# The order of the weight copies, the products and a table load in an expert loop of mixture-of-experts plus linear attention

**Profiler page.** How to read it: one execution, slowest core, us unless ns; L and a number is a source line. 1 busy time by engine, 2 the same in 40 slices (tenths; PEclk the granted TensorE clock), 3 DMA queues, 4 the chain that set the end, 5 groups by cost and what they waited for, 6 DMA issues and landing times.

```text
span 915.4 us, 18199 instructions
## 1 busy us (share of the span) xinstructions
PE 687.7 (75%) x4346; PEld 565.7 (62%) x4346; DVE 668.4 (73%) x1796; ACT 401.0 (44%) x1115; POOL 632.0 (69%) x516
## 2 busy tenths in 40 slices
PE   1335454507878878967878788799999999999996
PEld 1224352206767777857768687567777676777774
DVE  5889899923555555645546556499989999999995
ACT  2768683304566656745566657422112122111210
POOL 0277777777777777168888888888887888888200
PEclk9999999857999998979999999899999999999998
DMA  8622345415656665457767777533233343323200
GB/s 294 252 93 108 129 158 180 151 59 157 201 175 204 203 191 171 159 133 169 156 140 175 174 165 169 129 49 61 72 60 70 68 88 64 61 69 57 40 26 24
DMA packets 121751, 116.82 MB, mean 128 GB/s; under 512 B 16400, under 2 KB 104944, under 8 KB 121584
## 3 DMA queue, kind: packets, MB, share of 16 engines
q1 hardware_dynamic: 79728, 78.62, 27.8%
q0 software_dynamic: 41984, 37.78, 19.7%
HBM read 59.52 MB, written 56.82 MB: 127 GB/s over the span
## 4 chain that ended last, share of the span: by engine, by line
POOL 42%; PE 17%; issue 16%; DVE 12%; ACTq 5%; DMA 2%; ACT 2%; SPq 2%; DVEq 1%; POOLq 0%
POOL xres L449 25%; POOL expert_rows L424 14%; ACTq L248 4%; DVE xr L1232 3%; POOL W L445 3%; DVE xr L1239 3%; PE ob L739 3%; PE ob L827 2%; PE kvb L730 2%; PE bank L730 2%; PE bank L791 1%; PE bank L785 1%; PE bank L802 1%; DMA xin<-expert_rows 1%; PE ob L814 1%
## 5 line engine op out<-in xcount | busy, mean ns | idle before, releaser
L449 POOL DMA_INDIRECT xres<-expert_out,gidx x192 | 309.1, 1610 | 83.7 <-issue 57.9
L424 POOL DMA_INDIRECT expert_rows<-xr,sidx x256 | 251.2, 981 | 118.4 <-issue 80.9
L1163 DVE TENSOR_SCALAR lin<-bank 128x256 f32<-128x256 f32 x160 | 68.0, 425 | 126.8 <-PE bank L730 107.8
L719 PE MATMUL bank<-cst,xin 128*128 128x128 f32 x320 | 69.1, 300 | 80.8 <-issue 38.2
L739 PE MATMUL ob<-wslot,hid 128*128 128x128 f32 x640 | 109.6, 296 | 20.3 <-DVE hid L1171 18.3
L544 ACT ACTIVATE xT<-bank 128x256 f32<-128x256 f32 x160 | 63.6, 397 | 123.6 <-issue 64.7
L1155 DVE COPY wslot<-W 128x384 f32 x240 | 85.0, 382 | 39.2 <-PE ob L739 34.5
L730 PE MATMUL kvb<-xT,wslot 128*128 128x128 f32 x640 | 107.5, 294 | 1.9 <-ACT wslot L538 0.6
L739 PEld LDWEIGHTS ob<-wslot,hid 128*128 128x128 f32 x640 | 87.8, 199 | 33.7 <-DVE hid L1171 32.8
L730 PE MATMUL bank<-xT,wslot 128*128 128x128 f32 x640 | 103.2, 286 | 0.0
L805 PE MATMUL bank<-xr,cst 128*128 128x512 f32 x192 | 98.7, 610 | 3.7 <-DVE xr L1215 3.7
(11 more groups left out here) (164 smaller groups left out, 1285.7 us busy)
## 6 DMA issues: line engine op xcount, KB each, us to landing
xin<-expert_rows SPq DMA_DIRECT2D x320, 80.0 KB
expert_out<-yo SPq DMA_DIRECT2D x20, 512.0 KB
expert_out<-goh SPq DMA_DIRECT2D x20, 512.0 KB
W<-weights SPq DMA_DIRECT2D x1, 6144.0 KB, 18.7
expert_rows<-zeros SPq DMA_DIRECT2D x66, 80.0 KB, 17.9
spill<-xc SPq DMA_DIRECT2D x16, 320.0 KB, 2.2
expert_rows<-xr,sidx POOLq DMA_INDIRECT x256, 2.3
xc<-spill SPq DMA_DIRECT2D x16, 256.0 KB, 3.1
```

The costliest lines, as they stand in the source:

```text
L424: pool.indirect_dma_start(out=xs[g][:, :], out_offset=bass.IndirectOffsetOnAxis(ap=sidx[:, n:n + 1], axis=0), in_=row(s * TPS + t, 0, ROW) ...
L449: pool.indirect_dma_start(out=xres[:, (s * TPS + t) * E:(s * TPS + t + 1) * E], out_offset=None, in_=yd[g][:, :], in_offset=where, compute ...
L719: m = pe.transpose(XTB[q % 2][:, h * P:(h + 1) * P], xin[q][:, h * ROW:h * ROW + E], ident)
L1163: TS(lin[u][:], LNB[u][:, 0:2 * FT], 1.0 - LIMIT, 1.0 + LIMIT, ALU.max, ALU.min).then_inc(lin_ready, 1)
```

**Starting point.**

| | us |
|---|---|
| median of 3 runs | 919.03 (918.37 to 919.33) |
| the profiled execution | 917.32 |
| its span | 915.4 |
| PE / PEld / DVE / ACT / POOL busy | 687.7 / 565.7 / 668.4 / 401.0 / 632.0 |

**Task.**

```python
def _swiglu(h):
    glu = jnp.minimum(h[..., ::2], LIMIT)
    lin = jnp.clip(h[..., 1::2], -LIMIT, LIMIT)
    return glu * jax.nn.sigmoid(ALPHA * glu) * (lin + 1.0)
...
t = _rmsnorm(x, norm_scale)
g = t @ gate_w.T + gate_b
...
vals, idx = jax.lax.top_k(gf, K)
w = jax.nn.softmax(vals, axis=-1)
combine = jnp.zeros((T, E), dtype=tf.dtype).at[jnp.arange(T)[:, None], idx].add(w)
h1 = jnp.einsum('th,efh->tef', tf, w1) + b1
h = _swiglu(h1)
hw = h * combine[:, :, None]
out = jnp.einsum('tef,ehf->th', hw, w2) + combine @ b2
return x + out.reshape(B, S, H)
...
xn = _layernorm(x, axis=-1)
x = x + _L0_attn_ref(xn, L0_attn_W_qkv, L0_attn_W_out) + _L0_ffn_ref(xn, ...)
```

**Patch.** DVE copies both weights of every step, not of the even steps alone, and ACT's copy for the odd steps, its semaphore and its table of experts (`seconds`) are gone. In a DVE step the copies come behind `hid`, where they stood between `lin` and `hid`. On PE `down` of two steps before stands in front of `up`, and on ACT `rows_out` in front of `swish`.

```diff
--- before.py
+++ after.py
@@ -206,7 +206,7 @@
         pads_done = [sem(f"pads_done{g}") for g in range(GROUPS)]
         dummy_done, part_step = sems("dummy_done part_step")
         xs_loaded = [sem(f"xs_loaded{q}") for q in range(BODY)]
-        ft_done, xT_ready, w_ready, w2nd_ready, g_done, l_done = sems("ft_done xT_ready w_ready w2nd_ready g_done l_done")
+        ft_done, xT_ready, w_ready, g_done, l_done = sems("ft_done xT_ready w_ready g_done l_done")
         lin_ready, silu_ready = sems("lin_ready silu_ready")
         h_ready, y_done, y_ready = sems("h_ready y_done y_ready")
         y_stored = [sem(f"y_stored{b}") for b in range(2)]
@@ -532,11 +532,6 @@
             act.wait_ge(b1_in, 16)
             act.wait_ge(tabs_ready, GROUPS)
 
-            def weights_in(n, q, e):
-
-                act.wait_ge(y_done, since(n, BUFS - 1))
-                act.activation(wslot[q % BUFS][:, WROW:], W[:, ds(e * WROW, WROW)], ACT.Copy).then_inc(w2nd_ready, 1)
-
             def rows_in(n, q):
 
                 act.wait_ge(ft_done, n + 1)
@@ -562,10 +557,6 @@
 
                 return table(etab[0:1, ds(n * 2, 2 * count)], mybir.EngineType.Activation, NE - 1)
 
-            def seconds(n, count):
-
-                return table(etab[0:1, ds(n * 2 + 3, 4 * count - 3, 4)], mybir.EngineType.Activation, NE - 1)
-
             def buffer_free(g, i, q):
                 return i * 16 + 16 * (g * BODIES + 1) if q % BUFS == 0 else None
 
@@ -573,16 +564,13 @@
 
                 n = i * BODY + g * NT
                 out = experts(n, BODY)
-                second = seconds(n + 2 * AHEAD, BODY // 2 - (AHEAD // 2 if last else 0))
                 for q in range(BODY):
                     if not last or q < BODY - AHEAD:
                         rows_in(n + (q + AHEAD), q + AHEAD)
-                    swish(n + q, q)
                     if not first or q >= AHEAD:
                         r = q - AHEAD
                         rows_out(n + r, r % BODY, out[2 * q:2 * q + 2], buffer_free(g, i if r >= 0 else i - 1, r % BODY))
-                    if q % 2 and (not last or q < BODY - AHEAD):
-                        weights_in(n + (q + AHEAD), q + AHEAD, second[q // 2])
+                    swish(n + q, q)
                 if last:
                     out = experts(n + BODY, AHEAD)
                     for r in range(BODY - AHEAD, BODY):
@@ -590,7 +578,6 @@
                         rows_out(n + r, r, out[2 * q:2 * q + 2], buffer_free(g, i, r))
 
             for g in range(GROUPS):
-                weights_in(g * NT + 1, 1, seconds(g * NT + AHEAD, 1)[0])
                 for q in range(AHEAD):
                     rows_in(g * NT + q, q)
                 tiles(g, 0, first=True)
@@ -719,11 +706,9 @@
                     m = pe.transpose(XTB[q % 2][:, h * P:(h + 1) * P], xin[q][:, h * ROW:h * ROW + E], ident)
                 m.then_inc(ft_done, 1)
 
-            def up(n, q, second):
+            def up(n, q):
                 pe.wait_ge(xT_ready, ready(n))
                 pe.wait_ge(w_ready, n + 1)
-                if q % 2:
-                    pe.wait_ge(w2nd_ready, second)
                 for c, (B, emptied, done) in enumerate(((GLB, silu_ready, g_done), (LNB, lin_ready, l_done))):
                     pe.wait_ge(emptied, since(n, 1))
                     for h in range(2):
@@ -746,9 +731,9 @@
                 for q in range(BODY):
                     if not last or q < BODY - AHEAD:
                         turn(n + (q + AHEAD), (q + AHEAD) % BODY, i * 32 + 32 * (g * BODIES + (q + AHEAD) // BODY + 1))
-                    up(n + q, q, i * (BODY // 2) + (g * NT + q + 1) // 2)
                     if not first or q >= AHEAD:
                         down(n + (q - AHEAD), (q - AHEAD) % BODY)
+                    up(n + q, q)
 
             for g in range(GROUPS):
                 for q in range(AHEAD):
@@ -1173,7 +1158,7 @@
             def experts(n, count):
 
                 at = table(etab[0:1, ds(n * 2, 2 * count)], mybir.EngineType.DVE, NE - 1)
-                return [at[2 * i:2 * i + (1 if i % 2 else 2)] for i in range(count)]
+                return [at[2 * i:2 * i + 2] for i in range(count)]
 
             def tiles(g, i, first=False, last=False):
 
@@ -1181,10 +1166,10 @@
                 at = experts(n + 2 * AHEAD, BODY - AHEAD if last else BODY)
                 for q in range(BODY):
                     up(n + q, q)
+                    if not first or q:
+                        hidden(n + (q - 1), (q - 1) % BODY)
                     if not last or q < BODY - AHEAD:
                         weights_in(n + (q + AHEAD), q + AHEAD, at[q])
-                    if not first or q:
-                        hidden(n + (q - 1), (q - 1) % BODY)
 
             for g in range(GROUPS):
                 at = experts(g * NT + AHEAD, AHEAD)
```

**Predicted.** The prediction took a PE-DVE dependence ring in the expert stage as the bound: 2.5 us a step, a turn of 20.6 against 18.3 us, times 20, 46 us more, so 964 us, 8 times in 10 between 946 and 988.

**Effect.** The kernel now needs 4.2% more time.

| | before | after |
|---|---|---|
| median, us | 919.18 (918.37 to 921.89) | 958.16 (956.41 to 959.07) |
| ratio | | 1.0416, 95% interval 1.039 to 1.0443 |
| span of the profiled execution, us | 915.4 | 956.5 |
| mean granted clock of TensorE | 0.938 | 0.957 |

A forecast was written before the change was run, and what follows sets the result against it.

The forecast's parts named there:

- the ring: Expert stage, PE and DVE: `down(n-2)` needs `hid(n-2)`, behind `lin(n-1)`, which needs `up(n-1)`; every step walks it, 2.5 us.
- That the stage moves the end one for one: Expert stage, 20 turns of 8 steps: what it gains or loses moves the kernel's end equally.
- The sum of the ring: Expert stage, each step: pieces 0.46, 0.55, 0.45, 0.64 and 0.42 give 2.5 us a step, 20.2 us a turn.
- The start of a turn: Expert stage, DVE: copies and table load (1.32 us) end about 0.4 us after `lin` could start.
- the turn of 18.3 us: Expert stage before the change: 8 steps, from 19 store intervals between 227.6 and 575.3 us; 20.6 us predicted after.
- the removal on ACT: Expert stage: odd steps' copy (0.52 us) and one table load per turn go; the remaining load should hide behind slack.
- The strongest way to the other side: Expert stage: pipelining brings the ring to 2.15 us a step, a turn to 17.6, kernel 905 us; faster had 0.04.
- The clock: Whole kernel: at nine tenths or more in most slices; longer PE gaps could lower it, widening the range upward.

**Why the prediction was right.**

**The main cause.** The kernel went from 919 to 958 us because the change closed a ring between PE and DVE. The second product (`down`) of two steps before needs `hid`; DVE makes that behind `lin` of the step before, and `lin` needs that step's first products. With the second product in front of the next first products, nothing is left for PE to do in between but two transposes. The step takes 2.45 us in place of 1.85. Two ways of opening the ring show it: with PE's order alone undone the kernel took 869.0 us, and with PE's order kept and `hid` put ahead of `lin` on DVE it took 866.7 us. Both have a step of 1.56 us, and both keep DVE's 80 more copies and ACT's new order, which therefore are not the cause. With PE's order alone changed in the kernel before, so that the copies stand inside the ring, it took 1027.4 us.

**That the stage moves the end one for one.** The prediction said so from DVE at nine tenths in the attention and POOL idle at the end. It held: of 41.1 us between the spans, 39.4 were there at the last store of the expert stage. In all nine kernels of this case, from 867 to 1027 us, the end comes 332 to 337 us after that store, though POOL's gathers begin anywhere from 373 to 448 us.

**The sum of the ring.** It was predicted as 2.5 us a step from pieces of the trace before: 0.46, 0.55, 0.45, 0.64 and 0.42. Measured were 0.47, 0.55, 0.45, 0.64 and 0.34, which is 2.45. The one piece that was mis-sized is `lin` to `hid`: the prediction took the whole recorded length of a DVE operation, and the next operation in line starts 0.34 us after its start, 0.08 us earlier. The trace before has the same distance: `lin` at 304.28, the copies behind it at 304.62. The ring is 0.07 us shorter than predicted, which is 11 us over 160 steps.

**The start of a turn.** The prediction added 0.4 us for DVE's copies and register load behind the last step. The step that holds the load took 2.55 us against 2.45, so it was 0.1 us, and the 20 turns cost 6 us less than predicted.

**What kept the total near.** Eight steps with one load took 19.73 us, from `ob` at 442.19 to `ob` at 461.92, where 20.6 were predicted: 0.87 us less, 17 us over 20 turns. But the turn of 18.3 us it was set against is an average over 19 intervals, and one of these holds the change from the first group to the second. The same average after is 20.16 us, 0.43 above the turn inside a group, or 8 us. The prediction left that out on one side. The `yo` stores show where it lies. Those inside a group are about 1.4 us further apart than before. The interval across the groups went from 25.7 to 29.9 us, and the last one of each group from 14.1 to 18.4 and from 14.7 to 18.5. In those three intervals ACT had no long wait before, so the ring had none to hide there; that is a reading, and no run separates it. So 46 - 17 + 8 is 37 us, and the medians differ by 39. The predicted 964 us was good to 6 us, partly because two errors had opposite signs.

**What the removal on ACT was worth.** The prediction gave it nothing, because ACT has slack in a longer step. That held nearly: with ACT's copies and its second register load put back into the changed kernel it took 963.5 us, a ratio to before of 1.0474 (1.0412 to 1.0537) against 1.0416 (1.039 to 1.0443). The times alone do not separate the two, but the trace shows a turn 0.27 us longer, so the removal was worth some 5 us. What was missed is its size where the ring is open. In the old orders, giving DVE all copies and leaving the second load out took the kernel to 881.5 us, and merging the two loads into one, with ACT's copies kept, took it to 877.5 us. So the change holds a part worth 41 us in the old orders, and the ring both costs its own time and hides most of that gain: from 881.5 us, the copies behind `hid` (with the results ahead of Silu on ACT) lead to 869.0, and PE's order then to 958.2.

**The strongest way to the other side.** The prediction's way to a faster kernel, 905 us, asked for a ring of 2.15 us through pipelining. The pieces of a chain of dependences did not overlap, but for the 0.08 us above.

**The clock.** The range was widened upward in case PE's gaps lowered the granted clock. They didn't: over the expert stage the granted clock was 0.94 before (220 to 580 us) and 0.99 after (220 to 620 us). The stretch from 300 to 400 us, before and then after (us, PE, PEld, DVE, ACT, POOL busy, PEclk, DMA share, GB/s):

```profile
300.00:400.00 100.00, 79.28 (x584) 71.95 (x584) 53.41 (x147) 59.53 (x191) 56.09 (x57) 0.91 0.56 176
```

```profile
300.00:400.00 100.00, 74.03 (x569) 64.54 (x570) 55.05 (x163) 51.46 (x161) 52.80 (x54) 1.00 0.53 164
```

The clock was at its upper level, 2.4 GHz, through this stretch after the change, with gaps of 0.63 us in every step; before, it had fallen to 1.2 GHz for part of it, next to the long wait at a turn's start. There PE had stood 1.39 us and the four matmuls of `kvb` then took 1.08 us, not 0.61; the granted clock from 308 to 310 us was 0.50:

```profile
307.30 0.38 ACT L544 ACTIVATE xT<-bank 128x256 f32<-128x256 f32 x1 [4.19 <-issue]
...
307.73 0.69 PE L719 MATMUL bank<-cst,xin 128*128 128x128 f32 x2 [1.39 <-ACT xT L544]
...
308.21 1.08 PE L730 MATMUL kvb<-xT,wslot 128*128 128x128 f32 x4
```

**What to carry to other kernels.**

Before moving a consumer ahead of a producer in an engine's order, write down for each wait the operation that releases it and what stands in front of that operation on its own engine; if the list comes back to the operation moved within one step, its period is the sum of the ring, and busy shares will not show it. Of a change with several parts, price each part with the others absent: a load and its copies that are worth 41 us in one order are worth some 5 us in a slower one. When a ring is opened, expect the next limit: here PE then waited up to 18.6 us for its rows. A ring can be opened on either engine, and here moving one line on DVE did as much as PE's order.

**What the hardware showed that was not expected.**

**Register loads on ACT.** At a turn's start in the kernel before, ACT loads 16 neighbouring values and then 4 values at a stride of four. The instructions of line 248 on ACT, in two stretches (count: shortest/median/longest in ns, first and last start):

```profile
L248 ACTq TENSOR_LOAD <-etab x1: 1275/1275/1275, 302.7 to 302.7; - x1
```

```profile
L248 ACTq TENSOR_LOAD <-etab x1: 2981/2981/2981, 304.1 to 304.1; - x1
```

The load of 4 values took 2.98 us, the one of 16 took 1.28. With both tables in one load of 24 neighbouring values, that one took 1.56 us (1557 ns, at 294.7 us of its trace).

Whether the stride or the place behind another load makes the 2.98 us was not tried. The Trainium skill, "DMA: Bandwidth & Descriptors", section "Latency and other measured facts", gives a floor of about 600 ns for such a load. The traces here go lower, to 278 ns for the shortest on ACT, and the measurement decides.

**Operations in line on DVE.** An operation with a recorded length of 0.42 us is followed by the next 0.34 us after its start, where that one waits for nothing else. Sums of chained DVE operations should use distances between starts.
